# Loads of query and key parts in the first attention: repeated rows split into DMAs of 24, 12 or 8 rows

## The diff under test

A DMA that read a row once and wrote it to three places, by a source that repeats along a leading axis of three, is replaced by three plain DMAs. A load has 16 DMAs instead of 6, and the count that the waits look for follows. What is read, what is written and in which places is the same.

```diff
-        def repeated(rows):
-            return rows.rearrange("r h t -> r (h t)").rearrange("(o r) n -> o r n", o=1).to_broadcast([PARTS, rows.shape[0], 4 * WW])
-        sp.dma_start(Q[0:QC, it, g, :, :], repeated(self.q[g].rearrange("b (d h) t -> (b d) h t", h=H)[:, heads, :])).then_inc(sem, 16)
+        straight = self.q[g].rearrange("b (d h) t -> (b d) h t", h=H)[:, heads, :]
+        turned = self.qr[g].rearrange("b (d h) t -> (b d) h t", h=H)[:, heads, :]
+        n, r = PARTS * DH, PARTS * DR
         for a in range(PARTS):
-            n = PARTS * DH
-            sp.dma_start(K[a * n:(a + 1) * n, it, g, :, :],
-                         repeated(self.k[g, a].rearrange("(d h) t -> d h t", h=H)[:, heads, :])).then_inc(sem, 16)
-        sp.dma_start(Q[QC:QC + QR, it, g, :, :],
-                     repeated(self.qr[g].rearrange("b (d h) t -> (b d) h t", h=H)[:, heads, :])).then_inc(sem, 16)
+            sp.dma_start(Q[a * n:(a + 1) * n, it, g, :, :], straight).then_inc(sem, 16)
+            for b in range(PARTS):
+                at = a * n + b * DH
+                sp.dma_start(K[at:at + DH, it, g, :, :],
+                             self.k[g, a].rearrange("(d h) t -> d h t", h=H)[:, heads, :]).then_inc(sem, 16)
+            sp.dma_start(Q[QC + a * r:QC + (a + 1) * r, it, g, :, :], turned).then_inc(sem, 16)
         sp.dma_start(K[QC:QC + QR, it, g, :, :], self.kr[g].rearrange("a (r j) t -> (a r) j t", j=4)).then_inc(sem, 16)
 
-LOADS_A = 1 + PARTS + 2
+LOADS_A = 2 * PARTS + PAIRS + 1
```

## The computation

```python
B, S, _ = x.shape                      # 4, 1024, 128; 16 heads, D_H = 8, D_HR = 4
c_q = x @ W_DQ
Qc = (c_q @ W_UQ).reshape(B, S, N_HEADS, D_H).transpose(0, 2, 1, 3)
Qr = rope((c_q @ W_QR).reshape(B, S, N_HEADS, D_HR).transpose(0, 2, 1, 3))
c_kv = x @ W_DKV
Kc = (c_kv @ W_UK).reshape(B, S, N_HEADS, D_H).transpose(0, 2, 1, 3)
Kr = jnp.broadcast_to(rope((x @ W_KR)[:, None, :, :]), (B, N_HEADS, S, D_HR))
scores = jnp.einsum('bhqd,bhkd->bhqk', concat([Qc, Qr]), concat([Kc, Kr]))
weights = softmax(where(causal, clip(scores, -80, 80), -inf) / sqrt(12))
attn = jnp.einsum('bhqk,bhkd->bhqd', weights, V)
```

## Where the time went without the edit

| what | us |
| --- | --- |
| median of 3 runs | 615.18 (614.07 to 618.06) |
| the profiled execution's own time | 613.26 |
| its span (slowest core; all: 596.4 to 611.2) | 611.2 |
| TensorE busy / ScalarE busy / VectorE busy | 500.4 / 298.4 / 355.3 |
| first attention, exp on ScalarE (L962) | 69.3 busy, 39.5 idle before it |

### Profiler output for the unedited kernel

How to read it: one execution, slowest core, us unless ns; L and a number is a source line. 1 busy time by engine, 2 the same in 40 slices (tenths; PEclk the granted TensorE clock), 3 DMA queues, 4 the chain that set the end, 5 groups by cost and what they waited for, 6 DMA issues and landing times. The chain is left out here.

```text
span 611.2 us, 9294 instructions; the slowest of 8 cores (596.4 to 611.2 us)
## 1 busy us (share of the span) xinstructions
PE 500.4 (82%) x3319; PEld 291.7 (48%) x3319; DVE 355.3 (58%) x857; ACT 298.4 (49%) x511; POOL 103.5 (17%) x124
## 2 busy tenths in 40 slices
PE   4603989998797299999998978798999758978796
PEld 2302443453453144434433363555677537966475
DVE  3802657784434288987885062565788746433486
ACT  3513768885434115446666863434235553533442
POOL 3340000000002100000000000011666544021165
PEclk9855778888687659979999996876999977977699
DMA  7432222100000532110000000001000000000000
GB/s 192 106 113 81 88 88 87 68 2 4 7 0 22 131 66 71 36 36 1 3 2 2 1 5 4 3 1 40 1 2 1 1 1 0 1 1 1 2 0 18
DMA packets 17325, 19.68 MB, mean 32 GB/s; under 512 B 3712, under 2 KB 15168, under 8 KB 17024
## 3 DMA queue, kind: packets, MB, share of 16 engines
q1 hardware_dynamic: 15824, 17.92, 10.4%
q10 hardware_dynamic: 1456, 1.16, 0.8%
HBM read 15.53 MB, written 3.31 MB: 31 GB/s over the span
## 5 line engine op out<-in xcount | busy, mean ns | idle before, releaser
L962 ACT ACTIVATE attn0s_Pr<-attn0s_scores 128x1024 f32<-128x1024 f32 x72 | 69.3, 1023 | 39.5 <-PE attn0s_scores L896 39.5
L1395 PE MATMUL attn2s_rows<-attn_K,attn_Q 72*128 72x512 bf16 (+3 forms) x192 | 58.7, 369 | 13.0 <-DMA attn_Q<-attn_q 11.4
L896 PE MATMUL attn0s_scores<-attn_Q,attn_K 108*128 108x128 bf16 (+3 forms) x288 | 46.5, 319 | 26.5 <-DMA attn_K<-attn_kr 26.5
L1478 ACT ACTIVATE attn2s_Pr<-attn2s_scores 128x1024 f32<-128x1024 f32 (+1 forms) x48 | 41.2, 884 | 52.1 <-PE attn2s_scores L1417 36.9
L1519 DVE TENSOR_REDUCE attn2s_near<-attn2s_rows 128x1 f32<-128x384 f32 (+3 forms) x88 | 51.9, 637 | 24.2 <-PE attn2s_rows L1401 23.3
L2004 POOL TENSOR_TENSOR X<-X,moe_part 128x512 f32<-128x512 f32 x44 | 55.9, 1269 | 48.0 <-DVE X L1958 30.4
L1844 PEld LDWEIGHTS moe_y<-experts_w2T,moe_glu 128*128 128x128 f32 x384 | 50.4, 193 | 22.1 <-issue 20.6
L1835 PE MATMUL moe_h<-XnT,experts_w1T 128*128 128x512 f32 x96 | 53.5, 650 | 4.3 <-PEq L59 4.3
L980 DVE TENSOR_SCALAR attn0s_Pr<-attn0s_Pr 128x1024 f32<-128x1024 f32 x56 | 38.5, 693 | 27.2 <-ACT attn0s_Pr L962 26.8
L1904 ACT ACTIVATE moe_glu<-moe_limited 128x512 f32<-128x512 f32 x48 | 30.2, 630 | 46.2 <-DVE moe_limited L1928 46.2
L1844 PE MATMUL moe_y<-experts_w2T,moe_glu 128*128 128x128 f32 x384 | 50.8, 277 | 0.0
(11 more groups left out here) (371 smaller groups left out, 865.2 us busy)
## 6 DMA issues: line engine op xcount, KB each, us to landing
attn_Q<-attn_q SPq DMA_DIRECT2D x8, 288.0 KB
attn_K<-attn_k SPq DMA_DIRECT2D x24, 96.0 KB
attn_Q<-attn_q SPq DMA_DIRECT2D x6, 384.0 KB
experts_raw<-in_L_ffn_mlp_w_dram SPq DMA_DIRECT2D x4, 512.0 KB
attn_Q<-attn_qr SPq DMA_DIRECT2D x8, 144.0 KB
attn_K<-attn_kr SPq DMA_DIRECT2D x8, 144.0 KB
c_tables<-const_tables_dram SPq DMA_DIRECT2D x1, 897.5 KB, 10.1
attn0w_tab<-const_turn_dram SPq DMA_DIRECT2D x1, 896.0 KB, 7.5
```

Of the source, the lines that this page charges most:

```text
L896: mm = pe.matmul(scores[:, half(n, j // 2), j % 2, at:at + w], K[:, it, kb // TW, j, kb % TW * P:(kb % TW + 1) * P], Q[:, it, q0 // WW, j, ...
L962: act.activation(Pr[:, n % NPR, 2 * h:2 * h + 2, :], scores[:, half(n, h), :, :], ACT.Exp, scale=scale).then_inc(s_exp, 1)
L1395: mm = pe.matmul(bank[:, at:at + n], Q[0:QC, half, it, j, qb % TW * P:(qb % TW + 1) * P], K[0:QC, k0:k0 + n], start=(at == 0), stop=not di ...
L1478: act.activation(Pr[:, slot(n), 2 * h:2 * h + 2, 0:w], scores[:, h, :, 0:w], ACT.Exp, bias=C["far"][:, 1:2] if unseen else 0.0, scale=scal ...
```

## On the chip

Faster: a run takes 3.5% less time than it did.

The kernel after takes 593.4 us (median of 4 runs, 590.84 to 594.69) beside 615.32 us before (614.07 to 618.06): a ratio of 0.9645, 95% interval 0.9599 to 0.9692, 21.9 us less. The profiled execution took 590.84 us, its slowest core 589.1 us. On the chip used for the last three experiments the cores of one die stood at a lower clock and took longer in several executions, so times set side by side there are taken from the other executions, and the marks inside the attention come first.

What follows compares the result with a forecast made beforehand. First attention was taken to wait for loads carried by about three engines. Savings of 9.4 us and the 2.8 us wait make 12.2, less about 1 given back: 615.2 - 11.2 = 604.0 us, range 597 to 611 us.

Steps and rivals of the forecast that it cites:

- a repeated DMA is dealt out along its leading axis of three: First attention's loads: about three engines carry everything, 10 to 13 us per 864 KB load; more leading rows cut transfer to about 5.
- Sixteen short DMAs at 0.45 us, 7.2 us a load: Load issue in first attention: sixteen DMAs at 0.45 us with the gap, issued in 7.2 us, landing about 2 us later.
- The other side of the forecast: Short DMAs cost 0.71 us to issue, last pair lands about 5 us late, about 620 us; slower by over 1%: 0.05.
- The second half's scores near 49.5 us instead of 58.9, the next pair of loads near 64: First attention: own half's load lands 9.4 us earlier; the next pair lands before the first iteration is through near 67 us.
- The reason that was given for the earlier issue: First load no longer holds three engines against the second half's stores, so own half's load starts near 40 us, not 44.8.
- the iterations after the first pair of loads waited for no load: Later iterations of the first attention waited for no load in the profile before, so they stay as they are.
- 1 us given back to a lower granted clock: About 1 us of the 12.2 us is lost to TensorE working denser at a granted clock already below full.
- the prediction had 2.8 us: First attention: the 2.8 us wait until 79.37 us goes, as the next pair of loads lands before the first iteration ends.

Runs made afterwards that it cites:

- the last three experiments: Source row leading in six DMAs, repeated DMAs halved by heads (eleven), and the kernel after again: 604.3, 611.9 and 599.4 us, beside 609.2 us for the kernel before.

## Looking back

### Why the prediction was wrong in its size

The prediction forecast 604.0 us, 11.2 us less; 21.9 us were measured. Point by point:

- **That a repeated DMA is dealt out along its leading axis of three, so that some three engines carry a load whatever the issue costs.** Right, and shown: with the same six DMAs of the same sizes, and the query rows still read three times, but the source row leading, a load came every 4.5 us; with the DMAs cut into eleven and the axis of three leading, every 10.3 us as before. The number it was read from agreed by luck: 17.9% of sixteen engines' time (2.9 engines) was an average over 64 to 134 us, and the last 14 us of that had next to no traffic. In 64 to 90 us the share was 23.5%, 3.8 engines, since bursts fall into it; between the bursts, in 88 to 92 us, it was 0.19, 3.0 engines. The Trainium skill, in "DMA: Bandwidth & Descriptors", section "Why a DMA increments its semaphore by 16 and not by 1", has the rule: the number of engines is the largest one up to 16 that divides the slowest dimension of both sides. The trace agrees: that largest number is three for an axis of three, and 0.19 of sixteen is 3.0.
- **Sixteen short DMAs at 0.45 us, 7.2 us a load.** Right on the core of the profile: 0.42 to 0.45 us each, 7.4 us a load. The even-numbered cores were faster, with loads every 5.7 to 7.0 us. The other side of the forecast, 0.71 us for a short DMA and a loss of 5 us, did not come about.
- **The second half's scores near 49.5 us instead of 58.9, the next pair of loads near 64.** Right in size: they started at 48.53 us, 10.4 us earlier, and iteration 1 started at 64.99 us after 0.64 us of waiting. Of the 10.4 us, 6.1 come from an earlier issue of that load (38.71 us instead of 44.81) and 4.3 from less time between its issue and the scores (9.8 us instead of 14.1). The reason that was given for the earlier issue, that the first load no longer holds three engines against the stores it waits for, is not shown: with the DMAs cut into eleven and the axis of three still leading, the load was issued at 38.8 to 44.1 us as well (median of the cores 40.6), and with six DMAs and the rows leading at 40.6 to 43.7 us (41.8). What sets that moment stays open.
- **That the iterations after the first pair of loads waited for no load, and so would stay as they were.** This step failed. It was true of the core that the profile of before showed, in that one execution: TensorE stood at a granted clock of 0.81, an iteration took it 21 to 22 us, and two loads take 20 to 21 us, so the loads stayed hidden behind TensorE. A second profile of the same kernel had TensorE at 1.00 in 100 to 118 us on all cores; there iterations 1 to 3 waited 4.55, 0.52 and 2.21 us for their loads, 7.3 us in all, and came every 20.1 to 20.5 us. In the kernel after they come every 17.8 us. From the second half's start to the end of the attention that second execution took 84.6 us and the kernel after 74.2, 10.4 us less, where the prediction had 2.8 us. Of these, 6.6 us are shorter waits; the other 3.8 us go with the lower clock around two of the waits (0.52 and 0.76 on average over 7 us each), which is argued from the windows and not tried by itself.
- **1 us given back to a lower granted clock.** Not seen: in 64 to 118 us the kernel after ran at 1.00 on all cores.

**The main cause** of the measured gain is thus one: the loads of the first attention come faster because the repeated DMAs, with three along their leading axis, are gone. It pays twice. By medians of the cores, the second half's scores start 10.0 us earlier (48.4 us instead of 58.4 in the second profile of the kernel before), and the iterations no longer go at the pace of the loads (73.9 us from there to the end of the attention instead of 83.3, 9.4 us). Each half was measured alone: with only the first iteration's loads split the kernel took 604.79 us beside 612.46 us before, the attention ended at 133.1 us (median of the cores) instead of 142.8 in that second profile, and iterations still came every 20 us. With only the later loads split it took 607.96 us, the attention ended at 135.7 us, and no iteration after the first waited. The two savings at the end of the attention are 9.7 and 7.1 us, together 16.8; the full change saves 20.6 (122.2 us). Of the missing 3.8 us, 3.6 are in the start of the kernel with only the later loads split: its second half's scores began at 62.0 us (median) instead of 58.4. There the sixteen-DMA loads are queued behind the load of that half; that this is the reason is not shown.

The totals are less settled than the attention. The two partial changes took 7.7 and 4.5 us off the total, 12.2 together, where the full change took off 21.9; and on another chip the full change took off only 9.8 us (599.4 beside 609.2). The part of the kernel behind the attention took 463.1 and 470.3 us in the two profiles of the kernel before and 466.4 us in the kernel after, so totals move by several us for reasons that lie outside the change and were not found.

That the change itself raised the clock was the other reading of the two first profiles, in which the time from the second half's start to the end of the attention fell from 89.1 to 74.2 us while the clock went from 0.81 to 1.00. It fell with the second profile of the kernel before: at 1.00 in 100 to 118 us that kernel still took 614.89 us, and that stretch 84.6 us. So 4.5 of the 15.0 us go with the slow clock of one execution, and 10.4 us with the loads. The evidence stood in the first profile already, on cores that were not the slowest: core 6, at 1.00, waited 4.97, 1.04 and 2.33 us for the loads of iterations 1 to 3.

### What to carry to other kernels

Look at what leads a DMA, and put the rows in front of a short repetition: a repetition of three in front of 24 or fewer rows left an 864 KB load at 10 us, and six DMAs of the same sizes with the rows in front came every 4.5 us. Where two limits lie within a few per cent of each other, as TensorE's 21 us and the loads' 20 to 21 us here, a profile names only the one that won in that execution; look at the cores with another granted clock before calling a wait absent. When taking a limit away, work the stage out against the next limit, not against the time that the profile shows: here that is ScalarE, whose eighteen exps fill 17.6 of the 17.8 us that an iteration takes in the kernel after. Take such a limit from busy time, which was 69.3 us for 72 exps; their mean duration of 1.02 us would give 18.4 us an iteration, more than was measured, as they overlap.

### What the runs showed of the hardware

The granted clock of 0.81 came and went from execution to execution, and by pairs of cores. In the kernel before it held cores 0 to 5 in 100 to 118 us and not cores 6 and 7, and in the second profile of that kernel all eight stood at 1.00 there. In the second profile of the kernel after it lay at 410 to 460 us, on cores 2, 3, 6 and 7 and not on the others, as its windows view shows for core 1 and core 3:

```profile
core 1: us, PE busy (x), PEclk, DMA share, GB/s
410.00:460.00 50.00, 44.63 (x247) 0.95 0.00 1
...
core 3: us, PE busy (x), PEclk, DMA share, GB/s
410.00:460.00 50.00, 50.00 (x238) 0.81 0.00 1
```

The cores with it spanned 590.4 to 598.5 us, those without 577.3 to 583.1 us, at least 7.3 us less. The cores with it stood at 0.81 again around 490 to 510 us, so the price of the one stretch is not separated. The metric takes the slowest core, so a pair of cores at 0.81 can hide part of what a change far ahead of it saves. Whether this is why that chip gave a smaller gain stays open, since the kernel before was not profiled there. The Trainium skill, in "TensorE: Matmul & The Clock Gate", section "Seeing it yourself", tells of a third state at 13/16 of the full clock, which a peak-current limit imposes on a whole die. The ratio agrees with the 0.81 measured; the extent does not, since in three profiles two cores of a die were at 0.81 or 0.82 and the other two at 0.95 to 1.00, and the measurement decides.
